# Window attention and a 5x5 depthwise convolution on one core: row shuffle for the softmax denominators, copies moved between engines, hidden activations laid out anew

## The chip, the cores and the metric

The kernel runs on one core of one Trainium2 chip. The metric is the device time of one execution in microseconds. Before the change the median of 3 runs is 9771.81 us (9751.37 to 9785.35).

## The reference

The input is `x` of shape (2, 96, 256, 256). Two layers are added to it, each behind a group normalization over 32 groups. The first is the part that matters here; in the reference's terms, cut down:

```python
# layer 0: overlapping 16 x 16 windows, step 14: 19 x 19 windows, two images
tok = windows(x)                        # (2 * 361, 256, 96)
y = layernorm(tok) * w + b
q, k, v = y @ wq, y @ wk, y @ wv        # 4 heads, 16 features for q and k, 24 for v
attn = softmax(q @ k.T / sqrt(16))
tok = (attn @ v) @ wproj + tok
x = windows_back(tok)                   # overlaps are averaged
h = gelu(layernorm(x) @ fc1 + b1)       # 96 -> 192 channels, per pixel
h = h + gelu(depthwise_conv_5x5(h) + db)
x = x + h @ fc2 + b2                    # 192 -> 96
```

The second layer clusters pixels in 8 x 8 regions by cosine similarity; the change does not touch it.

## The kernel before

The program is a sequence of stages with all engines synchronized between them: statistics of the input, first normalization, attention (`stage_attend`), normalization and first linear layer (`stage_expand`), depthwise convolution (`stage_conv`), second linear layer (`stage_contract`), statistics again, clustering. Between stages the data lie in DRAM tensors. Within a stage each engine has its own program; the engines meet by semaphores only, and each runs its program in the written order. `pipeline` writes such a program as a loop over tiles in which a step issues work for several tiles at once (for tile t + 2 the input, for t the scores, for t - 1 the exponentials, for t - 2 the output); `after(eng, s, per, t, k)` waits until semaphore `s` has counted `t * per + k`.

**Attention** makes one step for each of the 361 windows, both images together. Queries and keys are computed in fp32 into the PSUM bank `psM` (line 535) and split into three bf16 parts, `parts[.., 0..2]`: the high part is a cast from PSUM by ScalarE (601), the rest is subtracted by VectorE (683), the middle part is a cast of the rest by ScalarE (608), the low part is a subtraction by GpSimd (747, in `split`). Twelve DMAs on SP's queue (468 and 471) stack the parts into `qs` and `ks`, two steps before the scores use them. Scores are computed twice: as rows (487, eight units of two heads, reduced to maxima by VectorE at 665), and transposed, with the maxima subtracted (497, four units of 1024 columns), which ScalarE exponentiates (588). The maxima go through a transpose (524), a copy (674) and a DMA on ScalarE's queue (595) into rows of `qs`. The values' projection (556) also lands in `psM` and is copied to SBUF `vs` by VectorE (690). Attended values (509) land in `psO`, 32 rows for each head: rows 0 to 23 are values, row 24 of the 32 is the sum of the exponentials, since a column of ones stands in the values.

The output of window t - 2: ScalarE copies `psO` into `os_` (605); TensorE multiplies it with the 0/1 matrix `denom` (549), which puts row 24 of each head into all 32 rows of that head in `psO`; ScalarE takes logarithm (614) and exponential of the negative (616) into `rcp`, the reciprocals; VectorE multiplies (693); TensorE projects (573); ScalarE copies out (623); GpSimd adds the window into a strip (765, 766, 768) and loads and stores strips by DMA (723, 728). The order on TensorE in a step: transpose of the maxima, score units 0 and 1, queries and keys, unit 2, attended values (second image), units 3 and 4, transposed unit 0, denominators, unit 5, values' projection, transposed 1, unit 6, transposed 2, unit 7, output projection, attended values (first image), transposed 3. VectorE: copy 674, reductions 0 to 2, subtraction 683, reductions 3 to 5, values' copy, product 693, reductions 6 and 7, negated maxima (699, 701). ScalarE: cast 601, copy 605, cast 608, exponential 0, logarithm, exponential 616, exponentials 1 and 2, copy 623, exponential 3.

**Expand** makes 64 steps of four image rows. SP loads two inputs (938, 939) and stores the 192 hidden channels (945) into `hidden`. The image is folded there: column 4w + s becomes phase s, and the rows are cut into 9 blocks of 32 rows that overlap by 4, so that 4 phases x 32 rows are the 128 partitions of the convolution. ScalarE does the activations and changes its function table twice in a step (989, 998).

**Convolution** makes one step for each of the 192 channels. SP loads the channel of `hidden` (1115) into `hin` and its taps by four DMAs (1117), up to four channels ahead, and stores the sum (1123). GpSimd turns the taps into a band matrix (1134), TensorE multiplies (1146), ScalarE applies gelu (1162), VectorE adds the input (1177). A load waits until VectorE has finished the channel whose buffer it takes.

Of the kernel before, what the change touches and what calls it, by code (L numbers as in the profile page):

```python
# [57 lines left out]
def constants():  # L58
# [11 lines left out]
    denom = np.zeros((P, P), np.float32)  # L70
    for h in range(HEADS):
        denom[h * VW + DV, h * VW:(h + 1) * VW] = 1.0
    onecols = np.zeros((1, P), np.float32)
    onecols[0, DV::VW] = 1.0
# [5 lines left out]
    return dict(c_pairs=pairs, c_fold=fold, c_batch=batch, c_same=same, c_headc=headc, c_first=first, c_ident=ident, c_groups=groups, c_centre=centre, c_mean=mean, c_denom=denom, c_onecols=onecols)  # L80
# [296 lines left out]
def stage_attend(nc, e):  # L377
# [19 lines left out]
    with ExitStack() as ctx:  # L397
# [4 lines left out]
        def sem(name):  # L402
# [10 lines left out]
        denom = sb("denom", [P, P])  # L413
# [26 lines left out]
        t_mm, t_exp, pv_mm, o_sb, d_mm, d_ln, d_rcp, o_n, p_mm, p_sb, acc, fin = (  # L440
            sem(n) for n in ("t_mm", "t_exp", "pv_mm", "o_sb", "d_mm", "d_ln", "d_rcp", "o_n", "p_mm", "p_sb", "acc", "fin"))
# [7 lines left out]
        def _(sp):  # L449
            wsrc = ((w_in[:, 0:QK], a["L0_conv_wq"]), (w_in[:, QK:2 * QK], a["L0_conv_wk"]),  # L450
                    (w_in[:, 2 * QK:], a["L0_conv_wv"]), (denom[:], a["c_denom"]),
# [26 lines left out]
        def _(pe):  # L478
# [35 lines left out]

            def step(t, m, has):
# [65 lines left out]
        def _(act):  # L581
# [9 lines left out]
            def step(t, m, has):  # L591
# [14 lines left out]
                if has(t + 2):  # L606
                    after(act, qk_rest, 1, t + 2, 1)
                    nc.scalar.copy(parts[:, n % 2, 1, :], rest[:]).then_inc(qk_mid, 1)  # L608
                if has(t - 1):
                    exp(t - 1, 0)  # L610
                if has(t - 2):
                    after(act, d_mm, 1, t - 2, 1)
                    after(act, p_mm, 1, t - 2)
                    nc.scalar.activation(rcp[:], psO[:], ACT.Ln).then_inc(d_ln, 1)
                    after(act, d_ln, 1, t - 2, 1)
                    nc.scalar.activation(rcp[:], rcp[:], ACT.Exp, scale=-1.0).then_inc(d_rcp, 1)
                if has(t - 1):
                    exp(t - 1, 1)
                    exp(t - 1, 2)
# [9 lines left out]
        def _(dve):  # L629
# [12 lines left out]
            dve.wait_ge(w_loaded, 16 * (6 + HEADS))  # L642
# [25 lines left out]
            def step(t, m, has):  # L668
# [37 lines left out]
        def _(pool):  # L706
# [172 lines left out]
def stage_expand(nc, e):  # L879
# [9 lines left out]
    with ExitStack() as ctx:  # L889
# [26 lines left out]
        hid6 = e.hid.rearrange("(g c) s r k n -> g c s r k n", g=G)  # L916
# [10 lines left out]
        def _(sp):  # L927
# [5 lines left out]
            for t in range(-U, CH + 1):  # L933
# [6 lines left out]
                if 0 <= t - 1:  # L940
                    o = (m - 1) % U
                    after(sp, h_act, 2 * NT, t)
                    for k, r in places(t - 1):
                        for g in range(G):
                            sp.dma_start(hid6[g, :, :, r:r + RW, k, :],
                                         hid[:, o, g].rearrange("c s r b w -> c s r (b w)")).then_inc(stored[o], 16)
# [105 lines left out]
def stage_conv(nc, e):  # L1052
# [7 lines left out]
    with ExitStack() as ctx:  # L1060
# [44 lines left out]
        hid3 = e.hid.rearrange("m s r k n -> m (s r) (k n)")  # L1105
# [4 lines left out]
        def _(sp):  # L1110
            def step(t, m, has):
                if has(t + U):
                    c = t + U
                    after(sp, added, 2, t, 2)
                    sp.dma_start(hin[:, m].rearrange("p k b w -> p (k b w)"), hid3[bass.ds(c, 1)].squeeze(0)).then_inc(loaded[m], 16)
# [4 lines left out]
                if has(t - 1):  # L1120
                    o = (m - 1) % U
                    after(sp, added, 2, t)
                    sp.dma_start(z3[bass.ds(t - 1, 1)].squeeze(0), z[:, o].rearrange("p k b w -> p k (b w)")).then_inc(stored[o], 16)
            pipeline(sp, MLP, U, U, 1, step)
            for m in range(U):
                sp.wait_ge(stored[m], 16 * (MLP // U))
# [27 lines left out]
        def _(act):  # L1154
            act.preload_act_table_set("gelu_and_others")

            def step(t, m, has):
                after(act, added, 2, t - 1)
                after(act, c_mm, 1, t, 1)
                act.nop().then_inc(e.passed, 1)  # L1160
                bias_c = bias[:, t:t + 1] if isinstance(t, int) else bias[:, bass.ds(t, 1)]
                nc.scalar.activation(d[:, m % 2], ps[:, m % 2, :, 0:JN * NO], ACT.Gelu, bias=bias_c).then_inc(c_act, 1)  # L1162
            pipeline(act, MLP, U, 0, 0, step)
# [610 lines left out]
def build(nc, aps, out):  # L1774
# [10 lines left out]
    e.hid = dram("hidden", (MLP, PH, RS, NS, B * PW))  # L1785
# [57 lines left out]
```

## Time and profile before

| | us |
|---|---|
| median of 3 runs | 9771.81 |
| profiled execution | 9715.73 |
| its span | 9714.1 |
| TensorE busy | 8491.1 (87%) |
| VectorE busy | 6046.7 (62%) |
| ScalarE busy | 5531.9 (57%) |
| GpSimd busy | 1820.9 (19%) |
| attention, about | 700 to 4450 |
| expand, about | 4535 to 5665 |
| convolution, about | 5680 to 6530 |

A busy share is over the whole span; the stages have different limits, so the rows below are taken stage by stage. PE is TensorE, PEld its weight loads, DVE VectorE, ACT ScalarE, POOL GpSimd, SP the engine that issues most DMAs. `x1444` counts instructions; `L588` is line 588; what stands in brackets or behind the last bar is the idle time before an instruction and what ended it.

### The profile page before, as it was taken

Reading aid. Unit: us, or ns where it says so; the run is one execution under the profiler, and the core shown is the slowest. Engines: PE = TensorE matmul, PEld = TensorE weight load, DVE = VectorE, ACT = ScalarE, POOL = GpSimd, SP = SyncE. Lnnn points to the kernel's source line nnn. Section 1 sums busy time; section 2 is a strip of 40 time slices with the busy share of each in tenths; the row PEclk is TensorE's granted clock in tenths of the full one; section 3 lists DMA queues with packets and bytes.
Section 4 is the critical chain, followed back from the end, with each engine's and each line's share of the span. In section 5 each row is a group of like instructions: output and inputs, shape, how many; then the busy total and the mean of one; then the engine's idle time right before and its main releaser. Section 6 shows DMA issues by size and latency. Waiting matters only on the chain. (4 is left out here: it accounts for less than half of the span.)

```text
span 9714.1 us, 166508 instructions
## 1 busy us (share of the span) xinstructions
PE 8491.1 (87%) x47619; PEld 4250.7 (44%) x47619; DVE 6046.7 (62%) x11587; ACT 5531.9 (57%) x8674; POOL 1820.9 (19%) x2460
## 2 busy tenths in 40 slices
PE   2979999999999999996888879986766999989998
PEld 1325555555555555552322335542222555545554
DVE  6347777777777777774344446653334777757776
ACT  2976777777777777775888842221112444434444
POOL 0002333333333333332000012223332000000000
PEclk9989999999999999998999999997777999989999
DMA  7653333333333333323888889999997011111110
GB/s 270 201 173 94 115 108 101 103 113 110 102 101 113 114 101 102 109 96 99 197 197 192 197 228 306 307 290 274 285 273 208 26 52 52 39 39 52 52 52 26
DMA packets 1072225, 1376.88 MB, mean 142 GB/s; under 512 B 120994, under 2 KB 892258, under 8 KB 1053346
## 3 DMA queue, kind: packets, MB, share of 16 engines
q1 hardware_dynamic: 1029216, 1263.12, 45.2%
q0 software_dynamic: 30672, 110.12, 4.2%
q10 hardware_dynamic: 12274, 2.96, 0.1%
q8 instruction: 21, 0.34, 0.0%
q14 instruction: 42, 0.34, 0.0%
HBM read 655.98 MB, written 432.93 MB: 112 GB/s over the span
## 5 line engine op out<-in xcount | busy, mean ns | idle before, releaser
L665 DVE TENSOR_REDUCE at_mx<-at_psS 128x2 f32<-128x512 f32 x2888 | 1895.7, 688 | 378.7 <-PE at_psS L487 309.1
L588 ACT ACTIVATE at_pr<-at_psT 128x1024 f32<-128x1024 f32 x1444 | 1439.1, 1022 | 516.6 <-PE at_psT L497 516.6
L487 PE MATMUL at_psS<-at_ks,at_qs 96*128 96x256 bf16 x5776 | 997.9, 274 | 5.4 <-DMA at_ks<-at_parts 3.0
L497 PE MATMUL at_psT<-at_qs,at_ks 98*128 98x256 bf16 x5776 | 873.9, 273 | 97.4 <-DMA at_qs<-at_nmt 97.4
L1263 PE MATMUL ct_ps<-ct_zin,ct_w 96*96 96x512 f32 x1024 | 627.1, 781 | 291.2 <-DVE ct_out L1302 252.4
L1146 PE MATMUL cv_ps<-cv_hin,cv_band 128*128 128x390 f32 x2304 | 779.6, 496 | 87.5 <-POOL cv_band L1134 79.6
L487 PEld LDWEIGHTS at_psS<-at_ks,at_qs 96*128 96x128 bf16 x5776 | 506.5, 98 | 626.9 <-DVE at_mx L665 359.3
L509 PE MATMUL at_psO<-at_pr,at_vs 128*32 128x256 f32 x11552 | 773.0, 385 | 2.1 <-ACT at_pr L588 2.1
L1177 DVE TENSOR_TENSOR cv_z<-cv_d,cv_hin 64x1152 f32<-64x1152 f32 x384 | 539.4, 1405 | 315.5 <-ACT cv_d L1162 309.5
L497 PEld LDWEIGHTS at_psT<-at_qs,at_ks 98*128 98x128 bf16 x5776 | 522.4, 97 | 339.4 <-issue 281.5
L1146 PEld LDWEIGHTS cv_ps<-cv_hin,cv_band 128*128 128x128 f32 x2304 | 427.8, 190 | 439.6 <-POOL cv_band L1134 71.2
L747 POOL TENSOR_TENSOR at_parts<-at_rest,at_parts 128x512 f32 (+1 forms) x361 | 416.5, 1154 | 1082.7 <-ACT at_parts L608 1082.5
L1573 ACT ACTIVATE cl_fsq<-cl_ps_p 128x512 f32<-128x512 f32 x512 | 305.8, 597 | 543.2 <-PE cl_ps_p L1450 543.1
L1450 PE MATMUL cl_ps_p<-cl_g,cl_wft 97*128 97x512 f32 x1024 | 553.7, 624 | 44.8 <-ACT cl_g L1567 44.7
L1162 ACT ACTIVATE cv_d<-cv_ps,cv_bias 128x1170 f32<-128x1170 f32 x192 | 237.4, 1237 | 605.8 <-PE cv_ps L1146 493.6
L1276 ACT ACTIVATE ct_res<-ct_xin,ct_shift,ct_gain 96x1024 f32<-96x1024 f32 x128 | 151.7, 1232 | 755.4 <-DMA ct_ain<-attended 755.4
L1450 PE MATMUL cl_ps_p<-cl_g,cl_wvt 97*128 97x512 f32 x1024 | 577.2, 647 | 0.3
L972 PE MATMUL ex_ph<-ex_yt,ex_w1n 96*96 96x512 f32 x1024 | 516.7, 630 | 59.4 <-ACT ex_hid L1007 59.3
L1134 POOL COPY cv_band<-cv_bandr 128x256 f32<-128x256 f32 x192 | 219.3, 1142 | 1800.5 <-DMA cv_bandr<-taps_padded 1796.0
L1302 DVE TENSOR_TENSOR ct_out<-ct_ps,ct_res 96x512 f32<-96x512 f32 x256 | 159.5, 680 | 583.8 <-DMA x<-ct_out 534.2
L1263 PEld LDWEIGHTS ct_ps<-ct_zin,ct_w 96*96 96x96 f32 x1024 | 214.5, 217 | 703.6 <-issue 430.9
L509 PEld LDWEIGHTS at_psO<-at_pr,at_vs 128*32 128x32 f32 x11552 | 301.3, 109 | 485.1 <-ACT at_pr L588 282.7
(205 smaller groups left out, 14842.4 us busy)
## 6 DMA issues: line engine op xcount, KB each, us to landing
at_qs<-at_parts SPq DMA_DIRECT2D x2166, 64.0 KB, 2.5
at_ks<-at_parts SPq DMA_DIRECT2D x2166, 64.0 KB, 2.5
hidden<-ex_hid SPq DMA_DIRECT2D x144, 792.0 KB, 9.6
cv_hin<-hidden SPq DMA_DIRECT2D x192, 594.0 KB, 4.8
hidden_sum<-cv_z SPq DMA_DIRECT2D x192, 576.0 KB, 4.4
ct_zin<-hidden_sum SPq DMA_DIRECT2D x126, 768.0 KB, 15.7
at_ys<-y_normed POOLq DMA_DIRECT2D x152, 384.0 KB, 5.0
stats_xin<-x SPq DMA_DIRECT2D x24, 2048.0 KB, 7.1
```

Source lines behind the costliest of these rows:

```text
L487: mm = nc.tensor.matmul(psS[:, u % 2, (h % 2) * TOK:(h % 2 + 1) * TOK], qs[0:KQ, m, h, b * TOK + nt * P:b * TOK + nt * P + P], ks[0:KQ, m, ...
L497: mm = nc.tensor.matmul(psT[:, u % 2, h % 2, kt * TOK:(kt + 1) * TOK], ks[0:KM, m, h, b * TOK + kt * P:b * TOK + kt * P + P], qs[0:KM, m, ...
L509: mm = nc.tensor.matmul(psO[h * VW:(h + 1) * VW, b * TOK:(b + 1) * TOK], vs[:, m, b * 2 + kt, h * VW:(h + 1) * VW], pr[:, 2 * b + h // 2, ...
L588: nc.scalar.activation(pr[:, u].rearrange("p h k n -> p h (k n)"), psT[:, u % 2, :, :], ACT.Exp).then_inc(t_exp, 1)
L665: nc.vector.tensor_reduce(mx[:, 2 * hp:2 * hp + 2, b * 2 + nt], psS[:, u % 2, :].rearrange("p (h k) -> p h k", h=2), AX.X, ALU.max).then_i ...
L747: nc.gpsimd.tensor_tensor(part[:, 2, :], rest[:], part[:, 1, :], ALU.subtract).then_inc(qk_lo, 1)
L972: nc.tensor.matmul(ph[:, k % 2, :], w1n[:, k % 2 * C:(k % 2 + 1) * C], yt[:, o, s * T:(s + 1) * T], start=True, stop=True).then_inc(h_mm, 1)
L1146: mm = nc.tensor.matmul(ps[:, m % 2, j, 0:JN * NO].rearrange("p (k b o) -> p (k b) o", k=JN, b=B), band[:, m, sh].rearrange("p s r -> p (s ...
L1177: nc.vector.tensor_tensor(z[rows, m].rearrange("p k b w -> p (k b) w"), d[rows, m % 2].rearrange("p j (q o) -> p (j q) o", o=WB + 1)[:, :, ...
L1263: mm = nc.tensor.matmul(ps[:, s, :], w2[:, k, :], zin[:, m, k, :, s, :], start=(k == 0), stop=(k == G - 1))
L1450: nc.tensor.matmul(ps_p[:, u % 2, :], w[:, f * P:(f + 1) * P], g[:, m, h * T:(h + 1) * T], start=True, stop=True).then_inc(S["p_mm"], 1)
L1573: nc.scalar.activation(fsq[:, m, f, h * T:(h + 1) * T], ps_p[:, u % 2, :], ACT.Square).then_inc(S["f_sq"], 1)
```

## The change

Four edits. In attention the matrix `denom` and its product are gone; VectorE spreads row 24 of each group of 32 rows over the group with a row shuffle from `os_` into `rcp`, between reductions 3 and 4, and the logarithm works on `rcp` in place. The values' copy out of `psM` goes from VectorE to ScalarE, between exponential 616 and exponential 1. The cast of the middle part goes from ScalarE to GpSimd, ahead of the subtraction in `split`. And the DRAM tensor `hidden` is laid out with the row block outside of phase and row, so that expand stores runs of four rows and the convolution loads runs of one row; the convolution's store of the sum moves from SP's queue to ScalarE's.

```diff
 # TensorE
-                if has(t - 2):
-                    after(pe, o_sb, 1, t - 2, 1)
-                    nc.tensor.matmul(psO[:], denom[:], os_[:], start=True, stop=True).then_inc(d_mm, 1)
...
 # TensorE, attended values of the first image
-                    after(pe, d_ln, 1, t)
+                    after(pe, o_sb, 1, t)
 # ScalarE
                     nc.scalar.copy(os_[:], psO[:]).then_inc(o_sb, 1)
-                if has(t + 2):
-                    after(act, qk_rest, 1, t + 2, 1)
-                    nc.scalar.copy(parts[:, n % 2, 1, :], rest[:]).then_inc(qk_mid, 1)
                 if has(t - 1):
                     exp(t - 1, 0)
                 if has(t - 2):
-                    after(act, d_mm, 1, t - 2, 1)
-                    after(act, p_mm, 1, t - 2)
-                    nc.scalar.activation(rcp[:], psO[:], ACT.Ln).then_inc(d_ln, 1)
+                    after(act, spread, 1, t - 2, 1)
+                    nc.scalar.activation(rcp[:], rcp[:], ACT.Ln).then_inc(d_ln, 1)
                     after(act, d_ln, 1, t - 2, 1)
                     nc.scalar.activation(rcp[:], rcp[:], ACT.Exp, scale=-1.0).then_inc(d_rcp, 1)
+                if has(t + 2):
+                    after(act, v_mm, 1, t + 2, 1)
+                    after(act, pv_mm, 2, t - 1)
+                    nc.scalar.copy(vs[:, n].rearrange("p g v -> p (g v)"), psM[:]).then_inc(v_sb, 1)
 # VectorE
-                    for u in range(3, 6):
-                        reduce(t, u)
-                if has(t + 2):
-                    after(dve, v_mm, 1, t + 2, 1)
-                    after(dve, pv_mm, 2, t - 1)
-                    nc.vector.tensor_copy(vs[:, n].rearrange("p g v -> p (g v)"), psM[:]).then_inc(v_sb, 1)
+                    reduce(t, 3)
+                if has(t - 2):
+                    after(dve, o_sb, 1, t - 2, 1)
+                    after(dve, p_mm, 1, t - 2)
+                    dve.nop().then_inc(e.passed, 1)
+                    nc.vector.stream_shuffle(rcp[:], os_[:], [DV] * VW).then_inc(spread, 1)
+                if has(t):
+                    reduce(t, 4)
+                    reduce(t, 5)
 # GpSimd, split
+                after(pool, qk_rest, 1, p, 1)
+                after(pool, qk_lo, 1, p)
+                nc.gpsimd.tensor_copy(part[:, 1, :], rest[:]).then_inc(qk_mid, 1)
                 after(pool, qk_mid, 1, p, 1)
                 nc.gpsimd.tensor_tensor(part[:, 2, :], rest[:], part[:, 1, :], ALU.subtract).then_inc(qk_lo, 1)
 # hidden, its stores in expand and its loads in the convolution
-    e.hid = dram("hidden", (MLP, PH, RS, NS, B * PW))
+    e.hid = dram("hidden", (MLP, NS, PH, RS, B * PW))
-                            sp.dma_start(hid6[g, :, :, r:r + RW, k, :],
+                            sp.dma_start(hid6[g, :, k, :, r * B * PW:(r + RW) * B * PW],
-                    sp.dma_start(hin[:, m].rearrange("p k b w -> p (k b w)"), hid3[bass.ds(c, 1)].squeeze(0)).then_inc(loaded[m], 16)
+                    sp.dma_start(hin[:, m].rearrange("p k b w -> p k (b w)"), hid3[bass.ds(c, 1)].squeeze(0)).then_inc(loaded[m], 16)
 # the convolution's store: out of SP's step, into ScalarE's, behind the gelu of the next channel
-                    after(sp, added, 2, t)
-                    sp.dma_start(z3[bass.ds(t - 1, 1)].squeeze(0), z[:, o].rearrange("p k b w -> p k (b w)")).then_inc(stored[o], 16)
+                    after(act, added, 2, t)
+                    nc.scalar.dma_start(z3[bass.ds(t - 1, 1)].squeeze(0), z[:, o].rearrange("p k b w -> p k (b w)")).then_inc(stored[o], 16)
```

## Rows read from the trace of the kernel before

**Rows 1.** Attention: us; busy PE, PEld, DVE, ACT, POOL; clock, DMA, GB/s.

```profile
...
700.00:4450.00 3750.00, 3576.53 (x28477) 1991.21 (x28477) 2748.49 (x5052) 2640.99 (x3602) 1272.06 (x2168) 0.99 0.33 104
...
```

**Rows 2.** Timeline, a plain attention step: start, us, engine, operation [idle before].

```profile
...
2844.35 0.59 ACT L605 COPY at_os<-at_psO 128x512 f32<-128x512 f32 x1 [0.67 <-PE at_psO L509]
...
2844.64 1.29 DVE L665 TENSOR_REDUCE at_mx<-at_psS 128x2 f32<-128x512 f32 x2
2844.66 0.60 PE L497 MATMUL at_psT<-at_qs,at_ks 98*128 98x256 bf16 x4
...
2845.10 1.02 PE L549 MATMUL at_psO<-at_os,at_denom 128*128 128x512 f32 x2
2845.38 1.02 ACT L588 ACTIVATE at_pr<-at_psT 128x1024 f32<-128x1024 f32 x1
2845.54 0.10 PEld L487 LDWEIGHTS at_psS<-at_ks,at_qs 96*128 96x128 bf16 x1 [0.24 <-DVE at_mx L665]
2845.79 1.16 POOL L747 TENSOR_TENSOR at_parts<-at_rest,at_parts 128x512 f32 x1 [4.06 <-ACT at_parts L608]
2845.96 0.38 PE L487 MATMUL at_psS<-at_ks,at_qs 96*128 96x256 bf16 x2
...
2846.18 1.05 PE L556 MATMUL at_psM<-at_wv,at_xw 97*128 97x128 f32 x8
2846.30 0.59 ACT L614 ACTIVATE at_rcp<-at_psO 128x512 f32<-128x512 f32 x1
...
2846.93 0.63 ACT L616 ACTIVATE at_rcp<-at_rcp 128x512 f32<-128x512 f32 x1
...
2847.37 0.69 DVE L690 COPY at_vs<-at_psM 128x512 f32<-128x512 f32 x1 [0.29 <-PE at_psM L556]
...
2847.98 0.68 DVE L693 TENSOR_TENSOR at_rcp<-at_os,at_rcp 128x512 f32<-128x512 f32 x1
...
2848.17 0.38 PE L487 MATMUL at_psS<-at_ks,at_qs 96*128 96x256 bf16 x2
...
2848.71 1.10 PE L573 MATMUL at_psM<-at_rcp,at_wp 128*96 128x512 f32 x2 [0.16 <-DVE at_rcp L693]
...
```

**Rows 3.** Timeline, an attention step with strip loads and stores.

```profile
...
2991.65 0.63 ACT L616 ACTIVATE at_rcp<-at_rcp 128x512 f32<-128x512 f32 x1
...
2992.70 0.68 DVE L693 TENSOR_TENSOR at_rcp<-at_os,at_rcp 128x512 f32<-128x512 f32 x1
...
```

**Rows 4.** Line 989, once per expand step: ns, first and last start.

```profile
...
L989 ACT ACT_TABLE_LOAD  x64: 1283/1283/1283, 4535.6 to 5630.4; - x64
...
```

**Rows 5.** Timeline of expand: two steps that follow each other.

```profile
...
5104.35 1.28 ACT L989 ACT_TABLE_LOAD   x1
...
5121.46 1.28 ACT L989 ACT_TABLE_LOAD   x1
...
```

**Rows 6.** DMA view, convolution, 5700 to 6500 us: packets, share of engines.

```profile
...
DMA packets 298721, 243.62 MB, mean 305 GB/s; under 512 B 17568, under 2 KB 275232, under 8 KB 298719
...
q1 hardware_dynamic: 298719, 243.60, 101.0%
...
```

**Rows 7.** Groups by line, convolution: busy us, mean ns, idle before.

```profile
...
L1146 PE MATMUL cv_ps<-cv_hin,cv_band 128*128 128x390 f32 x2204 | 744.4, 496 | 56.5 <-POOL cv_band L1134 50.4 <-issue 6.1
...
L1162 ACT ACTIVATE cv_d<-cv_ps,cv_bias 128x1170 f32<-128x1170 f32 x183 | 226.3, 1237 | 571.7 <-PE cv_ps L1146 459.5 <-DVE cv_z L1177 112.2
...
```

**Rows 8.** Groups by line, attention, 2000 to 3000 us.

```profile
...
L768 POOL COPY at_av<-at_pw 96x512 f32 x5 | 3.1, 611 | 14.1 <-ACT at_pw L623 14.1
...
```

**Rows 9.** DMA view of the end of the convolution, 6526 to 6530 us.

```profile
...
DMA packets 1168, 0.59 MB, mean 147 GB/s; under 512 B 16, under 2 KB 1168, under 8 KB 1168
...
q1 hardware_dynamic: 1168, 0.59, 47.7%
...
```

**Rows 10.** DMA view of the end of expand, 5659 to 5662 us.

```profile
...
DMA packets 1476, 0.77 MB, mean 257 GB/s; under 512 B 16, under 2 KB 1476, under 8 KB 1476
...
q1 hardware_dynamic: 1476, 0.77, 106.5%
...
```

More of the change, by code:

```diff
@@ L69, in constants @@
     batch = (part[:, None] // (P // B) == np.arange(B)[None]).astype(np.float32)
[L70 to L74, printed above, removed]
     channel, feature = np.arange(P), np.arange(HD)
@@ L79, in constants @@
     first = np.broadcast_to(np.arange(NC1, 0, -1, dtype=np.float32), (P, 64, NC1)).copy()
-    return dict(c_pairs=pairs, c_fold=fold, c_batch=batch, c_same=same, c_headc=headc, c_first=first, c_ident=ident, c_groups=groups, c_centre=centre, c_mean=mean, c_denom=denom, c_onecols=onecols)
+    return dict(c_pairs=pairs, c_fold=fold, c_batch=batch, c_same=same, c_headc=headc, c_first=first, c_ident=ident, c_groups=groups, c_centre=centre, c_mean=mean)
 class Env:
@@ L412, in stage_attend @@
         n1w, n1b = sb("n1w", [C, 1]), sb("n1b", [C, 1])
-        denom = sb("denom", [P, P])
         half = sb("half", [C, 1])
@@ L439, in stage_attend @@
         maxrow = [sem(f"maxrow{m}") for m in range(U)]
-        t_mm, t_exp, pv_mm, o_sb, d_mm, d_ln, d_rcp, o_n, p_mm, p_sb, acc, fin = (
-            sem(n) for n in ("t_mm", "t_exp", "pv_mm", "o_sb", "d_mm", "d_ln", "d_rcp", "o_n", "p_mm", "p_sb", "acc", "fin"))
+        t_mm, t_exp, pv_mm, o_sb, spread, d_ln, d_rcp, o_n, p_mm, p_sb, acc, fin = (
+            sem(n) for n in ("t_mm", "t_exp", "pv_mm", "o_sb", "spread", "d_ln", "d_rcp", "o_n", "p_mm", "p_sb", "acc", "fin"))
         a = e.aps
@@ L450, in _ @@
             wsrc = ((w_in[:, 0:QK], a["L0_conv_wq"]), (w_in[:, QK:2 * QK], a["L0_conv_wk"]),
-                    (w_in[:, 2 * QK:], a["L0_conv_wv"]), (denom[:], a["c_denom"]),
+                    (w_in[:, 2 * QK:], a["L0_conv_wv"]),
                     (n1w[:], a["L0_conv_norm1_w"].rearrange("(c o) -> c o", o=1)),
@@ L641, in _ @@
             nc.vector.tensor_copy(identb[:], e.ident[:]).then_inc(ready, 1)
-            dve.wait_ge(w_loaded, 16 * (6 + HEADS))
+            dve.wait_ge(w_loaded, 16 * (5 + HEADS))
             dve.nop().then_inc(w_done, 1)
@@ L915, in stage_expand @@
         a4 = e.attn.rearrange("b c n -> c b n")
-        hid6 = e.hid.rearrange("(g c) s r k n -> g c s r k n", g=G)
+        hid6 = e.hid.rearrange("(g c) k s r n -> g c k s (r n)", g=G)
         block = ctx.enter_context(nc.Block())
@@ L944, in _ @@
                         for g in range(G):
-                            sp.dma_start(hid6[g, :, :, r:r + RW, k, :],
-                                         hid[:, o, g].rearrange("c s r b w -> c s r (b w)")).then_inc(stored[o], 16)
+                            sp.dma_start(hid6[g, :, k, :, r * B * PW:(r + RW) * B * PW],
+                                         hid[:, o, g].rearrange("c s r b w -> c s (r b w)")).then_inc(stored[o], 16)
             for m in range(U):
@@ L1104, in stage_conv @@
         NL = (1 + PH) * 16
-        hid3 = e.hid.rearrange("m s r k n -> m (s r) (k n)")
+        hid3 = e.hid.rearrange("m k s r n -> m (s r) k n")
         z3 = e.z.rearrange("m k s r n -> m (s r) k n")
@@ L1119, in step @@
                                              [[PH, RS], [TQ * PH, 2], [1, RS * PH]])).then_inc(loaded[m], 16)
-                if has(t - 1):
-                    o = (m - 1) % U
-                    after(sp, added, 2, t)
-                    sp.dma_start(z3[bass.ds(t - 1, 1)].squeeze(0), z[:, o].rearrange("p k b w -> p k (b w)")).then_inc(stored[o], 16)
-            pipeline(sp, MLP, U, U, 1, step)
-            for m in range(U):
-                sp.wait_ge(stored[m], 16 * (MLP // U))
+            pipeline(sp, MLP, U, U, 0, step)
         @block.gpsimd
@@ L1157, in step @@
             def step(t, m, has):
[L1158 to L1163, printed above, removed]
+                if has(t):
+                    after(act, added, 2, t - 1)
+                    after(act, c_mm, 1, t, 1)
+                    act.nop().then_inc(e.passed, 1)
+                    bias_c = bias[:, t:t + 1] if isinstance(t, int) else bias[:, bass.ds(t, 1)]
+                    nc.scalar.activation(d[:, m % 2], ps[:, m % 2, :, 0:JN * NO], ACT.Gelu, bias=bias_c).then_inc(c_act, 1)
+                if has(t - 1):
+                    o = (m - 1) % U
+                    after(act, added, 2, t)
+                    nc.scalar.dma_start(z3[bass.ds(t - 1, 1)].squeeze(0), z[:, o].rearrange("p k b w -> p k (b w)")).then_inc(stored[o], 16)
+            pipeline(act, MLP, U, 0, 1, step)
+            for m in range(U):
+                act.wait_ge(stored[m], 16 * (MLP // U))
         @block.vector
```

## The prediction

> **What bounds the kernel now.** I read the busy times by stage first, then the timeline of single attention steps, then the waits and the DMA view of the stages whose DRAM layout changes. Three of the six stages are touched: attention, expand, and the depthwise convolution.
>
> Attention takes about 3750 us, and in it TensorE is busy 95% of the time; VectorE and ScalarE stand at 73% and 70% [rows 1]. So TensorE's in-order queue sets the step, but not alone: in a plain step the projection of the attended values waits for VectorE's product of values and reciprocals and starts 0.05 us after it ends [rows 2]. That product is late because VectorE does the copy of the values' projection first (2847.37 to 2848.06), although the reciprocals were there at 2846.93 + 0.63 = 2847.56. In a step with strip loads or stores in flight everything is shifted, and the order is the same: reciprocals at 2991.65 + 0.63 = 2992.28, product at 2992.70 [rows 3]. In attention, then, the end of a step is set by one chain: first transposed scores, exponential, logarithm, exponential, product, projection.
>
> Expand: 64 steps start between 4535.6 and 5630.4, 17.38 us each on average [rows 4], a plain one 5121.46 - 5104.35 = 17.11 us [rows 5]. What is above the plain step is 63 x 0.27 = 17 us.
>
> Convolution: the queue's packets fill 101.0% of the 16 DMA engines over 800 us [rows 6], while TensorE is busy 744.4 us of the 800 and waits for the turned taps, so for loads [rows 7]. This stage is bound by the DMA engines, with TensorE 7% below.
>
> **The change part by part.** *Attention, denominators.* Removed: one product of 128 x 512 in two passes on TensorE, 1.02 us. It starts at 2845.10 and the sixth score unit behind it at 2845.96, so it occupies 0.86 us of the queue. Only a part comes back: the weights of that unit were released by VectorE's fourth reduction at 2845.54, so the unit can start at about 2845.64, 0.32 us earlier than 2845.96 [rows 2]. Everything behind it on TensorE (values' projection, second to third transposed scores, last score unit) moves up by 0.32: the last score unit would end at 2848.17 + 0.38 - 0.32 = 2848.23.
>
> Added: a row shuffle on VectorE between the fourth and fifth reductions. The trace has none. The nearest row is the product, also 128 x 512 in fp32 from SBUF to SBUF, 0.68 us [rows 2]; I bound it by nothing and by twice that, 1.37 us, and take 0.68. The Trainium skill, "VectorE: DVE Perf Modes", section "The perf-mode tier table", lets this instruction run at its slowest mode only, about 2400 ns for 2048 elements; a quarter of that is an estimate of 0.60 us, and the sum would be the same. The fourth reduction ends at 2844.64 + 0.65 = 2845.29, the copy of the values that the shuffle waits for at 2844.35 + 0.59 = 2844.94, so it adds no wait; it ends at 2845.97, before the logarithm can start (2846.30, behind the first exponential). Queued behind it are the reductions five and six: 2846.65 and 2847.30, both before the reciprocals are there. The margin of the logarithm is 0.2 to 0.3 us; a longer shuffle costs its excess in every step.
>
> *Attention, values' copy.* It leaves VectorE (0.69 us) and comes to ScalarE, after the second exponential of the denominators; its price there is that of ScalarE's other copy of this shape out of PSUM, 0.59 us [rows 2]. It then runs from 2847.56 to 2848.15: the values' projection is done by 2846.18 + 1.05 - 0.32 = 2846.91, so it does not wait. Behind it the second exponential of scores ends at about 2848.15 + 1.02 = 2849.17; the product that needs it cannot start before the projection's two passes are through. That leaves 0.2 to 0.3 us of cover.
>
> Without the copy, VectorE's product starts at 2847.56 + 0.12 (the gap between the end of the first transposed scores, 2845.26, and its exponential, 2845.38) = 2847.68 in place of 2847.98: 0.30 us earlier. The logarithm now reads SBUF, 0.63 in place of 0.59 us, which may take back 0.04. I take 0.29. The late step gives the same: 2992.40 for 2992.70 [rows 3]. TensorE is ready at 2848.23 and the product ends at 2848.36, so the chain still ends last. 361 patches x 0.29 = 105 us. Ends: 310 us gained (0.86 x 361) if the whole place of the matmul came back, and 61 us lost with a shuffle of 1.37 us: the logarithm would start at 2845.29 + 1.37 + 0.10 = 2846.76, 0.46 late, 0.17 more than the gain.
>
> *Attention, middle part of queries and keys.* The cast goes from ScalarE to GpSimd, ahead of the subtraction that is there. GpSimd's copy of 96 x 512 takes 0.611 us [rows 8]; I bound the cast by 0.6 and twice that. GpSimd sat idle for 4.06 us before the subtraction [rows 2], and the parts are consumed two steps later, so I cost it at nothing; if GpSimd fell behind by more than that, the score units would wait for their stacked rows. On ScalarE the cast lay before the first exponential, which waits for TensorE anyway: no gain.
>
> *Expand.* A store now writes runs of 2112 B, 384 for each DMA in place of 1536 of 528 B. The plain step is not bound by DMA, so only the 17 us above it can go. I take 12.
>
> *Convolution.* A channel's load was 128 runs of 4752 B and becomes 1152 of 528 B, and this is the stage with full DMA engines. Prices: at its end, when nothing but 512-byte runs of the store is left, 1168 packets take 47.7% of 16 engines x 4 us, 26.1 ns each [rows 9]; at the end of expand 528-byte runs alone take 106.5% of 16 x 3 us / 1476 = 34.6 ns [rows 10]. Over 800 us the engines give 12928 us; 275232 packets under 2 KB at 26.1 take 7184, so each of the 23487 large ones takes 245 ns (264 if the 17568 tiny ones are free) [rows 6]. Nine of 528 B cost 9 x 26.9 = 242 ns by the one price and 9 x 34.6 = 311 by the other. Against 245 to 264 that is -22 to +66 ns for each large packet; over the stage (23487 / 16, times 1.046 for all 192 channels) -34 to +101 us. I take the middle price, 30.8 ns: 277 - 245 = 32 ns, +49 us.
>
> The Trainium skill, "DMA: Bandwidth & Descriptors", section "How a descriptor splits into AXI transactions", speaks against this edit: a run that does not start on a 256-byte boundary is fetched from the boundary below. Runs of 528 B laid end to end start on all 16 offsets, on average 648 B for 528: an estimate of 33 ns and of +80 us in place of +49. The 34.6 ns of [rows 10] is of that size, but it is for writes, and from 96 partitions.
>
> The convolution's store moves from SP's queue, where it stood before the next channel's load, to ScalarE's. ScalarE has one activation of 1.24 us per channel [rows 7], the wait for the channel before is over by then, so it costs nothing there. SP's next loads no longer queue behind it; but with the engines full, that moves no end.
>
> **Sum.** -105 - 12 + 49 = -68 us. The profiled execution took 9715.73 us (span 9714.1), so it would take 9648. The timed median before is 9771.81, 56 us above; against it: 9704 us.
>
> **The rivals.**
> *A second queue frees the loads.* With the store on its own queue the engines overlap two queues and the convolution falls to TensorE's own time: 55.6 us of every 800, so -58 in the stage. For it: TensorE waits for loads all through. Against it: 101% of DMA time. Total -105 - 12 - 58 = -175: 9597.
> *TensorE is the bound in attention.* The whole 0.86 us comes back: -310 - 12 + 49 = -273: 9499. For it: 95% busy. Against it: the wait for the product, and the reduction that releases the sixth unit.
> *The 528-byte reads cost what the writes cost* (the alignment rule comes near to this): -105 - 12 + 101 = -16: 9756, no change to be told.
> *The shuffle is long* (slower). Its place is between two reductions and ahead of the logarithm; above 0.9 us it eats the gain, at 1.2 us the gain is gone, at 1.37 us attention loses 61: +61 - 12 + 49 = +98: 9870. For it: no row prices it, and none shows it beside a GpSimd that is at work. Against it: all of VectorE's rows of this shape lie near 0.69.
>
> **How the numbers follow.** Forecast 50% (own range 9660 to 9750), second queue 12%, TensorE 4%, dear reads 14%, long shuffle or another wait in its place 20%. Changes within 0.3%, 29 us, cannot be told from none. Faster: 0.41 + 0.12 + 0.04 + 0.03 = 0.60. Same: 0.07 from the forecast, 0.09 from the dear reads, 0.02 from a shuffle a little over its margin: 0.18. Slower: 0.22. The range goes from the second queue's side to halfway to the long shuffle: 9575 to 9825.
>
> **What would show it.** Right: attention's plain step 0.3 us shorter with VectorE's product right behind the reciprocals and TensorE still waiting for it; a shuffle of about 0.7 us; the convolution longer, with 528-byte packets of about 31 ns and a full DMA row. Wrong: a step shorter by over 0.6 us, a logarithm that waits for VectorE, score units that wait for stacked rows, or a convolution at TensorE's pace.

## The result and the profile after

The changed kernel takes 9521.53 us (median of 4 runs, 9516.14 to 9547.47) against 9761.59 for the kernel before beside it (4 runs, 9729.11 to 9785.35; three of them are those behind the forecast's 9771.81): ratio 0.9763, interval 0.9744 to 0.9782. It is 240 us faster where 68 were forecast, and lies below the range. Its profiled execution took 9547.47 us.

Attention by stretch (columns as in [rows 1]), the changed kernel:

```profile
700.00:4280.00 3580.00, 3307.97 (x27748) 1865.27 (x27749) 2735.86 (x5409) 2572.12 (x3599) 1504.36 (x2533) 0.99 0.36 110
```

TensorE is now busy 92% of attention, GpSimd 42% instead of 34%. To measure the stage I use the transpose of the maxima, once in each of the 361 steps; the last two numbers are its first and last start:

```profile
L518 PE MATMUL at_psM<-at_identb,at_nmx x361: 229/229/266, 738.1 to 4277.3; 128*32 128x128 bf16 x181
```

Before, the same row (line 524):

```profile
L524 PE MATMUL at_psM<-at_identb,at_nmx x361: 229/229/264, 728.9 to 4444.9; 128*32 128x128 bf16 x181
```

3716.0 - 3539.2 = 176.8 us less. The plain step of [rows 2] goes from one of these transposes to the next:

```profile
2841.34 0.23 PE L524 MATMUL at_psM<-at_identb,at_nmx 128*32 128x128 bf16 x1
...
2851.29 0.23 PE L524 MATMUL at_psM<-at_identb,at_nmx 128*32 128x128 bf16 x1
```

A plain step of the changed kernel, which answers to it:

```profile
2735.84 0.23 PE L518 MATMUL at_psM<-at_identb,at_nmx 128*32 128x128 bf16 x1
...
2739.41 0.61 POOL L742 CAST at_parts<-at_rest 128x512 f32 x1 [2.91 <-DVE at_rest L674]
2739.76 0.01 DVE L681 LOAD_MASK_SELECT at_rcp<-at_os  x1
2739.76 0.73 DVE L681 STREAM_SHUFFLE at_rcp<-at_os 128x512 f32<-128x512 f32 x1
2739.88 1.02 ACT L579 ACTIVATE at_pr<-at_psT 128x1024 f32<-128x1024 f32 x1 [0.45 <-PE at_psT L491]
...
2740.80 0.62 ACT L601 ACTIVATE at_rcp<-at_rcp 128x512 f32<-128x512 f32 x1
...
2741.45 0.63 ACT L603 ACTIVATE at_rcp<-at_rcp 128x512 f32<-128x512 f32 x1
...
2741.99 0.57 ACT L607 COPY at_vs<-at_psM 128x512 f32<-128x512 f32 x1
...
2742.12 0.69 DVE L687 TENSOR_TENSOR at_rcp<-at_os,at_rcp 128x512 f32<-128x512 f32 x1 [0.47 <-ACT at_rcp L603]
...
2742.86 1.10 PE L564 MATMUL at_psM<-at_rcp,at_wp 128*96 128x512 f32 x2 [0.37 <-DVE at_rcp L687]
...
2745.44 0.23 PE L518 MATMUL at_psM<-at_identb,at_nmx 128*32 128x128 bf16 x1
```

The chain is the forecast one: exponential, logarithm, exponential, product, projection. The shuffle ends at 2740.49, ahead of the logarithm; the product starts 0.04 us behind the reciprocals; TensorE waits 0.37 us for it. The step is 9.60 us, 0.35 shorter than the 9.95 of a plain step before.

That would be 126 us over 360 steps; most of the rest of the 177 is in another wait. PE's wait for the small transfer of the maxima (ScalarE's DMA of line 595, now 586), us and times, over the whole span, before and after:

```profile
PE at_psT L497 <- DMA at_qs<-at_nmt: 97.4, 130, 1.7
```

```profile
PE at_psT L491 <- DMA at_qs<-at_nmt: 43.6, 51, 1.9
```

Of 130 steps in which the first transposed scores came late, 51 are left.

Expand (line 986, was 989) answers to [rows 4]:

```profile
L986 ACT ACT_TABLE_LOAD  x64: 1283/1283/1283, 4369.5 to 5439.2; - x64
```

1069.7 us from the first to the last, 25 less than before. The plain step is still 17.10 us (4926.14 to 4943.24); what is gone is what lay above it.

The convolution, by the DMA view of 5500 to 6300 us, answers to [rows 6]:

```profile
DMA packets 487249, 243.95 MB, mean 305 GB/s; under 512 B 17586, under 2 KB 487246, under 8 KB 487246
## 3 DMA queue, kind: packets, MB, share of 16 engines
q1 hardware_dynamic: 273199, 135.82, 63.4%
q10 hardware_dynamic: 214047, 108.10, 45.2%
```

The loads' packets of 528 B are as dear as forecast: 0.634 x 16 x 800 us / 273199 = 29.7 ns, 31.7 if the 17586 small ones of the taps are counted as free (forecast 30.8). The estimate of 33 ns from the Trainium skill's page "DMA: Bandwidth & Descriptors", section "How a descriptor splits into AXI transactions", is 4 to 11% above that. But the shares of the two queues add up to 108.6%, the rate is the 305 GB/s of before, and the stage did not get longer:

```profile
L1137 PE MATMUL cv_ps<-cv_hin,cv_band x2304: 491/491/991, 5494.0 to 6324.5; 128*128 128x390 f32 x192
```

830.5 us from first to last, before 837.4:

```profile
L1146 PE MATMUL cv_ps<-cv_hin,cv_band x2304: 491/491/988, 5684.1 to 6521.5; 128*128 128x390 f32 x192
```

### The profile page after: what moved, and what is told of

Same layout as the page of the kernel before. It is cut to its first block and busy times, and to the rows that moved or that the text cites. A ratio compares the mean times of both kernels' runs of the same rounds, so it can differ in the third digit from the quotient of the medians.

```text
span 9545.9 us, 166288 instructions
## 1 busy us (share of the span) xinstructions
PE 8184.8 (86%) x46897; PEld 4117.1 (43%) x46897; DVE 6041.2 (63%) x11948; ACT 5463.1 (57%) x8674; POOL 2031.3 (21%) x2821
## 5 line engine op out<-in xcount | busy, mean ns | idle before, releaser
L481 PEld LDWEIGHTS at_psS<-at_ks,at_qs 96*128 96x128 bf16 x5776 | 481.8, 98 | 550.8 <-DVE at_mx L656 428.0
L1125 POOL COPY cv_band<-cv_bandr 128x256 f32<-128x256 f32 x192 | 199.5, 1039 | 1789.5 <-DMA cv_bandr<-taps_padded 1766.7
L969 PE MATMUL ex_ph<-ex_yt,ex_w1n 96*96 96x512 f32 x1024 | 489.3, 600 | 85.1 <-ACT ex_hid L1004 85.0
L564 PE MATMUL at_psM<-at_rcp,at_wp 128*96 128x512 f32 x722 | 398.9, 634 | 166.8 <-DVE at_rcp L687 166.8
```

The lines of the kernel that those rows point to most:

```text
L481: mm = nc.tensor.matmul(psS[:, u % 2, (h % 2) * TOK:(h % 2 + 1) * TOK], qs[0:KQ, m, h, b * TOK + nt * P:b * TOK + nt * P + P], ks[0:KQ, m, ...
L564: nc.tensor.matmul(psM[0:C, :], wp[:], rcp[:], start=True, stop=True).then_inc(p_mm, 1)
L969: nc.tensor.matmul(ph[:, k % 2, :], w1n[:, k % 2 * C:(k % 2 + 1) * C], yt[:, o, s * T:(s + 1) * T], start=True, stop=True).then_inc(h_mm, 1)
```

## The experiments

Expectations give a stage from its first to its last instruction on any engine (attention before 3836 us, after 3661); in the text I take the starts of the rows above, which differ by the same edits. A step is called late when the first transposed scores wait for the maxima.

**The parts by themselves.** e1 has the three edits of attention alone, e2 the layout and the store's queue, e3 the layout (store on SP as before), e4 the store on ScalarE's queue (layout as before); the core of e3 and of e4:

```diff
-    e.hid = dram("hidden", (MLP, PH, RS, NS, B * PW))
+    e.hid = dram("hidden", (MLP, NS, PH, RS, B * PW))
```

```diff
-                    sp.dma_start(z3[bass.ds(t - 1, 1)].squeeze(0), z[:, o].rearrange("p k b w -> p k (b w)")).then_inc(stored[o], 16)
+                    nc.scalar.dma_start(z3[bass.ds(t - 1, 1)].squeeze(0), z[:, o].rearrange("p k b w -> p k (b w)")).then_inc(stored[o], 16)
```

> The kernel before with the attention edits alone (shuffle, values' copy on ScalarE, cast on GpSimd); expand and convolution as before. If attention carries nearly all of the change: attention 3.66 ms long for 3.84 before, -175 us, ratio 0.982, plain step 9.60 us. If the three edits' gain of 240 us by the medians has a second large source in the DRAM edits: -105 to -130 us, ratio 0.987 to 0.989.

> The kernel before with the new layout of the hidden tensor and the convolution's store on ScalarE's queue; attention as before. By the two traces: expand -24 us, convolution -6, together -30, ratio 0.997. If the DRAM edits carry more than the traces show: -60 to -100 us, ratio 0.990 to 0.994. As it was forecast: +37 us, 1.004.

> The new layout alone, the store stays on SP's queue. Theory 'two queues overlap' (528-byte packets cost the engines more time, and only a second queue hides it): convolution +40 to +60 us, expand -24, total +15 to +35, ratio 1.002 to 1.004. Rival 'bytes' (the stage runs at about 305 GB/s whatever the packets and queues): convolution within 8 us of before, total -25, ratio 0.997.

> The store of the convolution on ScalarE's queue alone, the old layout. Theory 'two queues overlap': convolution -30 to -55 us (TensorE's own pace would be -58), expand as before, ratio 0.994 to 0.997. Rival 'bytes': convolution within 8 us of before, ratio 1.000.

| | us | ratio, interval |
|---|---|---|
| e1 | 9577.79 | 0.9829 [0.9813, 0.9845] |
| e2 | 9699.48 | 0.9964 [0.9951, 0.9977] |
| e3 | 9724.75 | 0.9998 [0.9985, 1.0011] |
| e4 | 9722.35 | 0.9984 [0.9975, 0.9994] |

Attention is the change: 1.7% of the 2.4%. The convolution in e3 (one queue, new layout) and e4 (two queues, old layout):

```profile
L1146 PE MATMUL cv_ps<-cv_hin,cv_band x2304: 491/491/991, 5656.0 to 6514.9; 128*128 128x390 f32 x192
```

```profile
L1140 PE MATMUL cv_ps<-cv_hin,cv_band x2304: 490/491/992, 5696.8 to 6526.8; 128*128 128x390 f32 x192
```

858.9 and 830.0 us; e2, with both, 830.4. The kernels with one queue and the old layout spread from 836 to 861 (before 837.4, e1 860.7, f1 835.8, f4 844.5, g3 844.3), those with two queues from 828.5 to 833.5 in ten traces, whichever the layout. So the second queue is worth 6 to 31 us, and with it the short runs cost nothing. What they cost on one queue is not shown, for e3 lies inside the spread of the kernels with long runs. By its ratio, the layout alone brings nothing, though expand is 24 us shorter in its trace; where these are lost is open. The DMA view of e3 (short runs, 5700 to 6500 us), then that of e1 (long runs, 5530 to 6330 us), each with one queue:

```profile
DMA packets 473789, 237.15 MB, mean 296 GB/s; under 512 B 17159, under 2 KB 473789, under 8 KB 473789
## 3 DMA queue, kind: packets, MB, share of 16 engines
q1 hardware_dynamic: 473789, 237.15, 108.2%
```

```profile
DMA packets 290744, 236.81 MB, mean 296 GB/s; under 512 B 17088, under 2 KB 267957, under 8 KB 290741
q1 hardware_dynamic: 290741, 236.78, 98.8%
```

Both move 296 GB/s. The summed share of the packets' time goes with the length of the runs, not with the number of queues: 108.2% (one queue) and 108.6 to 109.1% (two, the changed kernel and e2) with short runs, 98.8 to 101.2% (one queue) and 102.5% (two, e4) with long ones. So a share of 101% was no limit. Neither theory of e3 and e4 held whole; e1 and e2 came where the traces of the changed kernel had put them (0.982 and 0.997).

**What makes a step late.** One late step of the kernel before: the maxima's DMA on ScalarE's queue, GpSimd's store of a strip, its load, and the scores that wait (last column: idle time and what ended it):

```profile
2996.52 0.62 ACTq L595 DMA_DIRECT2D at_qs<-at_nmt  x1
...
2996.61 0.65 POOL L728 DMA_DIRECT2D attended<-at_av  x1 [0.21 <-issue]
...
2997.57 0.64 POOL L723 DMA_DIRECT2D at_ys<-y_normed  x1 [0.31 <-issue]
...
3000.20 0.61 PE L497 MATMUL at_psT<-at_qs,at_ks 98*128 98x256 bf16 x4 [0.70 <-DMA at_qs<-at_nmt]
```

The store is issued 0.09 us behind the maxima. GpSimd issues it when it has added a window into the strip, which waits for ScalarE's copy of the output (line 623). With the values' copy ahead of it on ScalarE, the output's copy starts 1.16 us before the next transpose instead of 1.44 (medians of the plain steps; the runs below that keep the values' copy on VectorE, f3, or move it alone, f4, have 1.44 and 1.16). Two steps of the changed kernel, the first not late, the second late:

```profile
2863.63 0.62 ACTq L586 DMA_DIRECT2D at_qs<-at_nmt  x1
...
2873.38 0.63 ACTq L586 DMA_DIRECT2D at_qs<-at_nmt  x1
```

```profile
2864.01 0.65 POOL L722 DMA_DIRECT2D attended<-at_av  x1 [0.21 <-issue]
...
2873.60 0.65 POOL L722 DMA_DIRECT2D attended<-at_av  x1 [0.21 <-issue]
```

```profile
2877.22 0.61 PE L491 MATMUL at_psT<-at_qs,at_ks 98*128 98x256 bf16 x4 [0.87 <-DMA at_qs<-at_nmt]
```

A store 0.38 us behind the maxima left no wait, one 0.22 us behind a wait of 0.87 us. In the first 1.5 us from the issue of the maxima, the packets that start on ScalarE's queue (q10, the maxima), GpSimd's (q0, the strips) and SP's (q1) are, in the first of these steps, where the strip's have not begun, and then in the second, where the maxima's have not:

```profile
q1 hardware_dynamic: 160, 0.13, 25.5%
q10 hardware_dynamic: 34, 0.01, 2.5%
```

```profile
q1 hardware_dynamic: 203, 0.16, 31.6%
q0 software_dynamic: 6, 0.02, 4.2%
```

Where the strip's packets start first, the maxima's come behind them. This holds at each of the 120 strip stores in this trace: in the 47 late steps the store's first packet starts before the maxima's first, in the other 73 behind it. The maxima's last packet ends 2.85 to 3.55 us behind the issue in the late steps, 1.51 to 1.81 in the others. f1 (before) and f2 (changed) issue store and load later, inside the next slot, behind its subtraction:

```diff
                     split(p - 1)
+                if between:
+                    between()
```

`between` is the strip's store and then its load.

> The kernel before, with GpSimd's strip store and strip load issued between the low part's subtraction and the next window's staging in place of behind the gather and ahead of the cast. Theory 'collision': the late steps (130 of 360, 0.93 us longer) come from strip transfers issued 0.1 to 1.3 us after the small DMA of the maxima; moved away, nearly all go: -100 to -120 us, ratio 0.988 to 0.990, and the wait of the transposed scores for that DMA falls from 97 us to under 20. Rival 'load': any strip transfer in a step delays it, wherever it is issued: within 20 us of before, the wait stays above 80 us.

> The changed kernel with the same move. Collision: the wait for the DMA of the maxima falls from 44 us to under 10, about 45 late steps of 1.1 us go, -45 to -55 us against the changed kernel, ratio to before 0.971 to 0.973. Load: no difference from the changed kernel, 0.976 to 0.978.

f1: 9705.23, 0.9965 [0.9948, 0.9981], with 64 waits for the maxima instead of 130; f2: 9551.87, 0.9804 [0.9788, 0.982], with 78 waits instead of 51 and no gain on the changed kernel. Neither theory had this. The traces show why: store and load, issued some 5 us behind one transfer of the maxima, are still moving at the next. In 63 of f1's 64 late steps, and in 77 of f2's 78, packets of the strips' queue start within 1.5 us of the issue of the maxima; of the steps that are not late this holds for 55 of 297 and 43 of 283. g3 puts the store right behind the transfer instead, by one wait in the kernel before:

```diff
                         if follows:
+                            after(pool, s_max, 8, i * NW + j, -15)
                             store(i - 1, j - (LAG + 2))
```

> The kernel before with one wait added on GpSimd: a strip's store is issued only after VectorE's first reduction of the same step (some 0.7 us later than now), so that it and the load behind it reach the queue after the small transfer of the maxima. Nothing else is changed. Theory 'order of issue': late steps fall from 130 to 40 or fewer, PE's wait for the maxima from 97 us to 35 or less, attention from 3836 to 3770 or below, ratio 0.994 or below. Rival 'bytes in flight': the maxima's transfer is slow whenever a strip's load or store is moving; late steps stay above 100, attention within 15 us of 3836. Rival 'GpSimd falls behind': the added wait delays the next slot and the score units wait for their stacked rows, attention longer than 3845, ratio above 1.001.

```profile
2931.10 0.62 ACTq L595 DMA_DIRECT2D at_qs<-at_nmt  x1
```

```profile
2932.80 0.66 POOL L728 DMA_DIRECT2D attended<-at_av  x1 [1.82 <-DVE at_mx L665]
```

```profile
PE at_psT L497 <- DMA at_qs<-at_nmt: 14.0, 11, 1.8
```

9643.00, ratio 0.9882 [0.9863, 0.9901]: of 130 waits 11 are left, attention is 102.2 us shorter (738.2 to 4352.0). The same bytes move, but the store is now issued 1.7 us behind the maxima, whose last packet ends 1.5 us behind its issue. So 'order of issue' is shown, and 'GpSimd falls behind' has fallen. 'Bytes in flight' has fallen only in its forecast that any store or load of the step makes it late: what makes a step late are strip bytes that move ahead of the maxima's, as f1 and f2 show too. The load moves along with the store here, and either can do it: of the 25 loads that the kernel before issues near the maxima without a store, the nine between 0.21 us ahead and 0.09 behind leave a late step, the 16 that come 0.14 to 0.27 us behind do not.

**Which edit of attention does it.** f3 is the changed kernel with the values' copy on VectorE again; f4 is the kernel before with that copy alone moved:

```diff
-                    nc.vector.tensor_copy(vs[:, n].rearrange("p g v -> p (g v)"), psM[:]).then_inc(v_sb, 1)
+                    nc.scalar.copy(vs[:, n].rearrange("p g v -> p (g v)"), psM[:]).then_inc(v_sb, 1)
```

> The changed kernel with the values' copy back on VectorE, between the sixth reduction and the product. Theory 'queue place': taking the denominators' matmul out moves the values' projection up 0.32 us and the copy and product with it, so the plain step stays at 9.60 to 9.65; but the output copy on ScalarE and with it GpSimd's strip DMAs come 0.27 us earlier again and all 7 steps of a strip are late: attention 55 to 80 us longer than in the changed kernel, ratio 0.983 to 0.986. Rival 'copy' (the forecast's chain: the gain is the copy's leaving VectorE): the plain step returns to about 9.95, attention +125 us or more, ratio 0.990 or above.

> The kernel before with the values' copy on ScalarE alone; denominators by matmul, cast on ScalarE. Queue place: TensorE reaches the output projection only at 0.16 us before today's time, so the plain step falls by 0.10 to 0.16 us, and the later output copy spares some late steps: -50 to -100 us, ratio 0.990 to 0.995. Copy: plain step 0.30 shorter, -110 us or more, ratio 0.989 or below.

f3: 9588.83, 0.9851 [0.9835, 0.9868]; f4: 9542.76, 0.9797 [0.978, 0.9813]. A plain step of f3, then one of f4:

```profile
2797.14 0.63 ACT L603 ACTIVATE at_rcp<-at_rcp 128x512 f32<-128x512 f32 x1
...
2797.26 0.68 DVE L684 COPY at_vs<-at_psM 128x512 f32<-128x512 f32 x1
...
2797.86 0.68 DVE L687 TENSOR_TENSOR at_rcp<-at_os,at_rcp 128x512 f32<-128x512 f32 x1
```

```profile
2724.10 0.23 PE L524 MATMUL at_psM<-at_identb,at_nmx 128*32 128x128 bf16 x1
...
2727.86 1.02 PE L549 MATMUL at_psO<-at_os,at_denom 128*128 128x512 f32 x2
...
2730.35 0.69 DVE L693 TENSOR_TENSOR at_rcp<-at_os,at_rcp 128x512 f32<-128x512 f32 x1 [0.51 <-ACT at_rcp L616]
...
2731.15 1.04 PE L573 MATMUL at_psM<-at_rcp,at_wp 128*96 128x512 f32 x2
...
2733.67 0.23 PE L524 MATMUL at_psM<-at_identb,at_nmx 128*32 128x128 bf16 x1
```

f3 came where 'queue place' had it (0.983 to 0.986), f4 where 'copy' had it (0.989 or below): each theory holds for one of the two edits. In f3 (plain step 9.64 us) there is no matmul ahead of the values' projection, so the copy comes 0.3 us earlier, and the product starts 0.09 us behind the reciprocals. In f4 the copy is out of the way, the matmul is still there, and TensorE no longer waits for the product (4 waits in all): a step takes 9.57 us. Each edit by itself takes 0.31 and 0.38 us out of the plain step of 9.95; they do not add, for both together take 0.35. What only the copy's move brings is the lag of the strip's store. f3 waits 134 times for the maxima, f4 47 times. Over the 120 strip stores of f4's trace: 42 issued up to 0.23 us behind the maxima or ahead of them, 40 of these late; 78 issued 0.26 to 0.39 us behind, none late. Before, all 120 lie between 0.52 us ahead and 0.11 behind, and all are late. The time between the issues does not decide by itself: in the changed kernel's trace 11 of the 77 stores that are 0.36 to 0.39 us behind are late, by 0.92 to 1.08 us. In these the maxima's first packet starts 1.8 us behind its issue instead of 1.3, again behind the store's. What delays it there is open; the two runs of the changed attention beside it, e1 and g4, have 6 and 12 such steps, and f4, g1 and g2, with the cast on ScalarE, none.

**The cast on GpSimd.** g2 is the changed kernel with the cast on ScalarE again, g4 the changed kernel itself beside it.

```diff
+                    nc.scalar.copy(parts[:, n % 2, 1, :], rest[:]).then_inc(qk_mid, 1)
-                nc.gpsimd.tensor_copy(part[:, 1, :], rest[:]).then_inc(qk_mid, 1)
```

> The changed kernel with one part undone: the middle part's cast is on ScalarE again, ahead of the first exponential. Theory 'GpSimd beside VectorE': the step of each strip in which VectorE's product takes 1.6 us instead of 0.7 beside GpSimd's subtraction is gone, attention 10 to 20 us shorter than the 3661 of the changed kernel, ratio 0.974 to 0.976. Rival 'ScalarE has no room for it': with three copies and a cast on ScalarE the values' copy and the second exponential come later, the plain step goes from 9.60 to 9.8 us or more, attention 3700 or more, ratio 0.981 or above. Rival 'off the path on both': attention within 8 us of 3661.

> The changed kernel itself, for a comparison with the three others on one chip: ratio 0.974 to 0.979, attention 3650 to 3670, expand 1116, convolution 854.

g2: 9508.73, 0.9743 [0.9727, 0.9758]; g4: 9523.81, 0.974 [0.9719, 0.9762]. The times do not tell them apart. The traces speak for 'GpSimd beside VectorE': attention 3519.7 us in g2 against 3539.2 and 3550.7 in two traces of the changed kernel, and 3534.9 in e1. In 17 steps of the changed kernel, about one in each strip, GpSimd has to finish a strip first (here from 2804.63 to 2808.8), so cast and subtraction come late, and VectorE's product falls beside the subtraction:

```profile
2809.55 1.15 POOL L744 TENSOR_TENSOR at_parts<-at_rest,at_parts 128x512 f32 x1 [0.19 <-POOL at_parts L742]
...
2809.63 1.62 DVE L687 TENSOR_TENSOR at_rcp<-at_os,at_rcp 128x512 f32<-128x512 f32 x1 [0.46 <-ACT at_rcp L603]
```

1.62 us instead of 0.69. In g2 and f4 no product is over 0.9. In the traces the move of the cast costs 15 to 31 us of attention: 13 to 15 in TensorE's waits for the product (153.0 us in g2, 166.1 to 167.6 in the others), 3 to 12 in late steps; the plain step is 9.60 us in both.

**A version that is faster.** g1 is f4 with the new layout and store queue; h1 is the changed kernel with the wait of g3, h2 is g1 with it.

> The kernel before with the values' copy moved to ScalarE and with the changed layout and the changed store queue of expand and the convolution; denominators by the matmul, the middle part cast on ScalarE, as before. Theory 'stages add': attention 3633 us as in the run with the values' copy alone, expand 1116, convolution 854; ratio 0.976 or below, level with the changed kernel or up to 28 us (0.3%) under it. Rival 'the shuffle carries the gain': with the denominators back on TensorE the kernel is slower than the changed one by 0.5% or more, ratio 0.981 or above.

> The changed kernel with the wait on GpSimd added: a strip's store goes out only after VectorE's first reduction of the same step. Theory 'two gains that add': late steps 15 or fewer, attention 3600 to 3620 (the 3661 to 3673 of the changed kernel less about 50), that is 115 to 135 below the 3735 of the kernel before with the same wait, which is the plain step's 0.35 us x 360; ratio 0.969 to 0.971. Rival 'the change had the late steps already': attention within 10 us of 3661, ratio 0.974 or above.

> The values' copy on ScalarE, denominators and cast as before, the changed layout and store queue, and the wait on GpSimd. Theory 'two gains that add': late steps 15 or fewer, attention 3585 to 3605 (3632 less 30 to 45), ratio 0.967 to 0.970, the shortest of all runs. Rival 'TensorE is the bound once the late steps are gone': its step of 9.57 us without a wait for the product stays, and steps behind a strip's transfers become longer elsewhere; attention above 3620, ratio 0.972 or above.

| | us | ratio, interval | attention, first to last transpose |
|---|---|---|---|
| g1 | 9498.48 | 0.9725 [0.9706, 0.9744] | 3510.2 |
| h1 | 9498.18 | 0.9745 [0.9725, 0.9765] | 3498.4 |
| h2 | 9463.24 | 0.971 [0.9691, 0.9729] | 3474.9 |

g1 shows that shuffle and cast are not needed: without them the kernel is at least as fast as the changed one ('stages add'). h2 is the shortest of all, 241 us of attention below the kernel before. By the ratios it lies 0.3 to 0.5% under the changed kernel (0.9763 and 0.974), and its interval still overlaps that of g4; h1 cannot be told from the changed kernel by its time, only by the trace. In h2 the waits for the maxima number 7, those for the product 7 (8.4 and 6.3 us). The expected ratios of h1 and h2 were missed by 0.001 to 0.004, though attention came out as expected in both ('two gains that add'). A stage nobody edited may lie between: the second linear layer took 893.1 us before, 893.6 in g4, 917.4 in h2, 921.1 in the changed kernel's first trace (first to last start of its matmuls), and 893 to 928 over all traces. What moves it is open.

h1 also splits the gain. With the wait in both kernels nearly all late steps are gone (11 and 5 are left), and the difference is what the steps gain otherwise, 3613.8 - 3498.4 = 115.4 us: the plain step's 126 less some 11, near the 13 to 15 that the cast costs in waits for the product. The wait is worth 102.2 in the kernel before and 40.8 in the changed one (52.3 by g4's trace), so 50 to 61 of them the change had taken already; with the first trace 115.4 + 61.4 = 176.8.

## Why the prediction was wrong

It was right that attention's step ends with one chain, that the product would follow the reciprocals, that the shuffle (0.73 us, forecast 0.68) hides between two reductions, that TensorE still waits; 'long shuffle' and 'TensorE is the bound' did not occur, nor 'the reads cost what the writes cost' (29.7 to 31.7 ns for 34.6). It was too slow by 182 us, in three terms and a rest:

- *"The late step gives the same"* failed, 72 us with the plain step. The plain step gave 115 us instead of 105 (0.35 a step: the product starts 0.04 us behind the reciprocals, not 0.12). The late steps gave 61 more (50 by the second trace), because the values' copy, placed ahead of the output's copy on ScalarE, made the strip's store later by 0.29 us, in most steps past the first packets of the maxima; f4, with that copy alone moved, has 47 late steps, f3, with all but it, 134. I had read [rows 3] as a plain step shifted; I had not asked what shifted it, nor followed ScalarE's queue to GpSimd's DMA and from there to the wait in the next step.
- *The convolution* failed, 56 us: forecast +49, in the traces -7. The price of a packet was right. The step that failed is "with the engines full, that moves no end", and with it the pricing of the stage by packet time: a share of 101% was taken as full, while short runs brought it to 108.2% on one queue (e3) and 108.6% on two, the latter at the rate of before. The rival 'second queue' had the direction, but not the size: the rate stayed at 305 GB/s, so the stage fell by 6 to 31 us and not by 58. What sets that rate is not settled by these runs.
- *Expand* gave 25 us instead of 12, 13 us. The mean of [rows 4] holds a first step of only 9.45 us; above 62 plain steps lay 25 us, not 17, and all of it is gone (every later step takes 17.10 to 17.11). SP's store instruction went from a median of 1169 to 480 ns.
- *The rest*, 41 us, belongs to no term of the sum. 10 are the base: the median of 4 runs is 9761.59, not 9771.81. By stages the change is 176.8 + 25.1 + 6.9 = 209 us, and the medians differ by 240; where the 31 between them lie, no run shows. The two profiled executions do not help: they differ by 168 only, since stages that no edit touches were longer in the later one, the second linear layer by 28.

72 + 56 + 13 + 41 = 182.

And one reading went unasked. The forecast moved the values' projection up by 0.32 us when the denominators' matmul goes, but gave the whole gain to the copy's leaving VectorE. Both edits cure the same wait: the matmul's 0.86 us bound the step only by making that copy late (f3), and once the copy is out of the way the matmul can stay (f4).

## What to carry over

When an engine's queue is reordered, follow not only who waits for the moved instruction but which DMAs are issued behind it, and what small transfer they then run ahead of or behind. Before an edit is made in several parts, ask of each whether it shortens the same wait. A DMA share of 100% says neither that the queue is full nor that a second one brings nothing; read the rate beside it, and compare runs.

## What the runs showed of the hardware

A transfer of 8 KB whose first packet starts behind that of one of 384 KB on another queue ends 2.6 to 3.6 us behind its issue, one whose first packet starts ahead after 1.5 to 1.8 (the kernel before, the changed kernel and f4: 207 and 153 transfers beside a strip's store); TensorE's wait is shorter than the difference, some 0.7 us in the kernel before and 0.8 in the changed one. VectorE's fp32 product of 128 x 512 from SBUF takes 0.69 us in a plain step and 1.62 beside GpSimd's fp32 subtraction of the same size. The row shuffle of that size takes 0.73 us, and the loading of its mask 0.01.
